# Delta rule: the clip bound's maxima turned by TensorE, the block inverse kept without negation, three of four block chunks loaded before the fourth is stored, and the last eight outputs drained in one batch

## The chip, the cores and the metric

One core of a Trainium2 chip. The metric is the time of one launch on the device, in microseconds (us). Its engines have names of their own in the profile: PE is TensorE (PEld its weight loads), DVE is VectorE, ACT is ScalarE, POOL is GpSimd, SP is SyncE, which here only issues DMAs. SPq rows are what SP's queue does. The 16 DMA engines of the core serve all DMAs. Each engine runs its own instructions in order and waits on semaphores for the others.

## The reference

Two layers on x of 4 x 1024 tokens of 128. The first (attention over the heads of one token, and a gated product of FP4 values) and the second's mixture of experts are not touched here. The change is in the second layer's gated delta rule, 16 heads of 64:

```python
def step(S, xs):
    kt, vt, qt, at, bt = xs
    v_old = jnp.einsum('bhij,bhj->bhi', S, kt)
    upd = vt - at[..., None] * v_old
    dS = upd[..., :, None] * kt[..., None, :]
    S = jnp.clip(at[..., None, None] * S + bt[..., None, None] * dS, -5.0, 5.0)
    ot = jnp.einsum('bhij,bhj->bhi', S, qt)
    return (S, ot)
...
y = ys.transpose(1, 0, 2, 3).reshape(B, T, C)
g = jax.nn.silu(jnp.einsum('btd,cd->btc', hidden_states, Wg) + bg)
out = jnp.einsum('btc,dc->btd', y * g, Wo)
```

## The kernel before

The recurrence over 1024 tokens is computed in blocks of 128 tokens. The 16 heads are worked off in 8 pairs (index c, from 0 to 7); a pair has 8 steps (index s, from 0 to 7), each 128 tokens of 2 heads of 4 sequences, so 8 instances. `run` (L1000) gives every engine the same series of steps: 8 "fill" steps, a loop of 7 rounds of 8 "main" steps, 8 "last" steps (pair 7), 8 "drain" steps and a "tail" step. Work is staged across steps: while the state of step n is worked on, keys and queries of step n + 8 are projected, and values of step n + 2.

Inside a block of 128 tokens the delta rule needs the inverse of a unit lower triangular matrix of 128 x 128 for each instance. It is built from 32 x 32 blocks on the diagonal. Four steps' `lower` matrices (8 instances x 4 blocks x 4 steps = 128 blocks, one to a partition) make a group, so there are 16 groups. A group's path:

- Step s = 3 or 7: DVE writes `lower` (L1920), SP stores it to `lower_d` (L1163), waits for its landing, and loads the 32 x 32 blocks of four steps into `blocks_l` (L1175).
- Step s = 0 or 4: ACT copies them turned to `blocks_x` (L1461); POOL then inverts all 128 in 30 rounds of two short operations (L1233, L1235), half in this step and half in the next. On ACT the copy stands behind `q_cols` (L1446), `full_prod` (L1450) and `v_cols` (L1454).
- Step s = 2 or 6: when POOL is done (semaphore `blocks_inverted`), ACT turns the result back into `blocks_l` (L1420, negated) and negates `blocks_x` in place (L1422). SP waits for both and stores them to `dinv_d` (L1106, two DMAs), and before it loads what this step needs from there (`corner`, L1133, and `inv_t`, L1136) it waits until both have landed.

In every step PE fills in the larger blocks of the inverse by products with `corner` and `lower_b` (L1556, L1623, L1668, L1700), then forms `w` (L1735), `u` (L1567, L1570), the outputs (L1593, L1596) and the state (L1608). L1556 is the first reader of the `corner` that SP loaded in the step before. L1668 is the last reader of the old one.

The clip at 5 is proved not to act rather than applied: bounds of the state are scanned over a pair (`clip_scan`, L1958, L1960, at the end of s = 7) and leave one maximum on each of 64 partitions (`worst`). In s = 0 of the next pair, SP stores these to memory (L1082), waits, and loads them as a row (L1085), both at the head of its step; DVE takes the maximum of the row and compares (`clip_verdict`, L1855, L1857), and POOL reads the flag (L1274) and runs an exact path if it was exceeded.

An output of step n goes to memory (`y_d`, L1094) and comes back 8 steps later (`y_in`, L1187), after the pair's flag, to be multiplied with Wo (L1679) and added to X (L1911). In the 8 drain steps only that is left: load, 4 products, add, with one buffer `y_in`, so the next load waits for the products of the last. After them one DMA writes all of X to the output (L1986).

SP's queue is in order. In a main step it issues, one behind the other: the verdict's two (s = 0 only), `decay` (L1073), `y_d` (L1094), `gamma` (L1099), `dinv_d` (L1106, s = 2 or 6), `lower_b` (L1111), gate (L1115), `q_cols_d` (L1121), `corner`, `inv_t`, `y_in` (L1187), `v_cols` (L1144), `lower_d` (L1163), `k_rows_d` (L1167), `r_norm_d` (L1169), `blocks_l` (L1175, s = 3 or 7). `waited` (L1016) only counts a semaphore up after a wait; SP's waits stand under that line.

Of the kernel before, what the change touches and what calls it, by code (L numbers as in the profile page):

```python
# [11 lines left out]
P = 128  # L12
# [3 lines left out]
def build_program(  # L16
# [35 lines left out]
    with ExitStack() as ctx:  # L52
# [714 lines left out]
        worst_d = nc.dram_tensor("worst_d", [NI * GROUPS, 1], F32).ap()  # L767
# [61 lines left out]
        worst_row = sb1("worst_row", [1, NI * GROUPS])  # L829
# [65 lines left out]
        s_tw = sem("worst_row_loaded")  # L895
        s_turn = sem("blocks_turned")
        s_neg = sem("blocks_negated")
# [61 lines left out]
        P6, P7 = banks[S6], banks[S7]  # L959
        EXT = P + HALO  # L960
# [14 lines left out]
        class Step:  # L975
            def __init__(self, c, s, stage):
# [10 lines left out]
                self.load_y_on = main or last or drain or (fill and s == NS - 1)  # L987
                self.check_on = (main or last or drain) and s == 0
# [88 lines left out]
        def sync_step(z):  # L1077
            sp, c, s, n, a, m, b1 = nc.sync, z.c, z.s, z.n, z.a, z.m, z.b1
            if z.check_on:
                sp.wait_ge(s_worst, c + 1)  # L1080
                waited(sp)
                sp.dma_start(worst_d, worst[0:NI * GROUPS, 0:1]).then_inc(s_tw, 16)  # L1082
                sp.wait_ge(s_tw, 32 * c + 16)
                waited(sp)
                sp.dma_start(worst_row[:], worst_d.rearrange("p o -> o p")).then_inc(s_tw, 16)  # L1085
            if z.kq_on:
                sp.wait_ge(s_pm, nth(a - 1, 2))
                waited(sp)
# [49 lines left out]
            if z.load_y_on:  # L1138
                load_y(sp, z)
            if z.vg_on:  # L1140
# [18 lines left out]
            if z.kq_on:  # L1159
# [10 lines left out]
                if s % 4 == 3:  # L1170
                    sp.wait_ge(s_st_low, nth(a, 16))
                    sp.wait_ge(s_st_x, 32 * (z.next_group + 1))
                    waited(sp)
                    src = lower_d[c + 1, s - 3:s + 1]
                    sp.dma_start(blocks_l[:], src.rearrange("q i e -> (q i) e")[:, 0:BL * P]  # L1175
                                 .rearrange("i (r y) -> i r y", y=P)[:, :, 0:BL]).then_inc(s_ld_blocks, 16)

        def load_y(sp, z):
            sp.wait_ge(s_op, nth(z.n))
# [5 lines left out]
            if z.check_on or z.fill:  # L1185
                sp.dma_start(w_o[:], wo_d[0 if z.fill else z.c]).then_inc(s_wo, 16)
            sp.dma_start(y_in[:], y_d.rearrange("c p b (s t) -> c s p b t", t=P)[0 if z.fill else z.c, z.s]).then_inc(s_ld_y, 16)  # L1187
# [28 lines left out]
        def invert_blocks(z):  # L1216
# [9 lines left out]
            if piece == 0:  # L1226
                pool.wait_ge(s_turn, z.group + 1)
                waited(pool)
                then(g.memset(diagonal(blocks_x), -1.0))
# [152 lines left out]
        def scalar_step(z):  # L1382
# [58 lines left out]
            if z.kq_on:  # L1441
# [4 lines left out]
                x.activation(q_cols[:, s], q_cols[:, s], ACT.Silu).then_inc(s_silq, 1)  # L1446
            if z.solve_on:
# [11 lines left out]
            if z.sub_on and s % 4 == 0:  # L1459
                act.wait_ge(s_ld_blocks, (z.group + 1) * 16)  # L1460
                x.activation(blocks_x[:], blocks_l[:].rearrange("p j i -> p i j"), ACT.Copy).then_inc(s_turn, 1)  # L1461
            if z.kq_on:
# [137 lines left out]
        def state_products(z):  # L1600
            pe, t_, s, n = nc.tensor, nc.tensor, z.s, z.n
            if z.out_on:
# [3 lines left out]
                if s < NS - 1:  # L1606
                    for h, b in PAIRED:
                        t_.matmul(P7[head(h), col(b, DH)], k_end[:, b, h, :], u_tok[:, HP * b + h, :], start=True, stop=True)  # L1608
                t_.transpose(P7[0:NI * GROUPS, 2 * P:3 * P], u_bound[:], ident[:]).then_inc(s_ds, 1)

# [27 lines left out]
        def keys_turned(z):  # L1638
            pe, t_, n, a = nc.tensor, nc.tensor, z.n, z.a
            if z.kq_on:  # L1640
                if z.out_on:
                    pe.wait_ge(s_state, nth(n))
                    pe.wait_ge(s_bt, nth(n))
                else:
# [26 lines left out]
        def out_projection(z):  # L1671
            pe, t_, c, s, n = nc.tensor, nc.tensor, z.c, z.s, z.n
            if z.proj_on:
                if s < 2:
                    pe.wait_ge(s_wo, (c + 1 + s) * 16)
                pe.wait_ge(s_xadd, nth(n - 1))
                pe.wait_ge(s_ld_y, nth(n - 1, 16))
                for b in range(B):
                    last = t_.matmul(PC[:, 0, col(b)], y_in[:, b, :], w_o[:], start=True, stop=True)  # L1679
# [44 lines left out]
        def w_product(z):  # L1724
            pe, t_, n, a, b1, nx = nc.tensor, nc.tensor, z.n, z.a, z.b1, z.sb % 2
            if z.solve_on:
# [3 lines left out]
                else:  # L1730
                    pe.wait_ge(s_state, nth(n))
                    pe.wait_ge(s_bt, nth(n))
                pe.wait_ge(s_inve[2], nth(b1))
# [172 lines left out]
        def add_projection(z):  # L1906
            dve, v, s, n = nc.vector, nc.vector, z.s, z.n
            if z.proj_on:
                dve.wait_ge(s_op, nth(n))
                xs = X[:].rearrange("p (b s) d -> p s b d", s=NS)[:, z.sp]  # L1910
                v.tensor_tensor(xs, xs, PC[:, 0].rearrange("p (b d) -> p b d", b=B), ALU.add).then_inc(s_xadd, 1)  # L1911
# [126 lines left out]
```

## Time and profile before

| | us |
|---|---|
| median of 3 runs | 2847.59 (2838.71 to 2857.29) |
| the profiled execution | 2842.73 |
| its span, first to last instruction | 2841.1 |
| mean granted clock of PE, share of full speed | 0.834 |

The three runs lie 18.6 us apart, 0.65% of the median. The 8 pairs' steps stand between 1120 and 2770 us of the span. Before them are the first layer and the fill, behind them the drain. A timeline row has its start from the span's beginning, its duration, engine, line, operation, output<-inputs, and in brackets how long the engine had stood and for whom.

### The profile page before, as it was taken

To read this page: it belongs to the slowest core of one execution; us is meant where nothing else is said; L and a number is where in the kernel's file an instruction comes from. 1 tells how busy PE (TensorE), PEld (TensorE's weight loads), DVE (VectorE), ACT (ScalarE), POOL (GpSimd) and SP (SyncE) were. 2 spreads that over 40 slices of the span, in tenths; PEclk is the share of its full clock that TensorE was granted. 3 is DMA by queue.
4 is the path that set the end of the run, shared out by engine and by line. 5 is a ranking of instruction groups with operands and counts; after the bars stand their busy time and mean duration, and the time that the engine had idled before them with its cause. 6 is when DMAs were issued, how large, how long until landed. Compare 5 with 4: busy or idle time off the path is not lost.

```text
span 2841.1 us, 56860 instructions
## 1 busy us (share of the span) xinstructions
PE 2111.6 (74%) x19725; PEld 1702.3 (60%) x19725; DVE 1827.9 (64%) x2822; ACT 1541.1 (54%) x3075; POOL 1063.1 (37%) x1408
## 2 busy tenths in 40 slices
PE   3378777777777356888887887887887887887782
PEld 1255555555555244777776776776776776776672
DVE  6897898888761255666676666676665666665331
ACT  2166556657546355565665565666665665664220
POOL 0033343433433023543551552652551652562410
PEclk9799989989989557788888888898888897888765
DMA  3000000000001545665665665666576676765422
GB/s 102 0 1 1 1 1 1 1 1 1 1 1 38 123 100 134 162 155 154 175 169 139 163 162 143 165 163 159 157 160 149 159 168 151 164 154 144 106 67 68
DMA packets 664214, 288.63 MB, mean 102 GB/s; under 512 B 220898, under 2 KB 648882, under 8 KB 663858
## 3 DMA queue, kind: packets, MB, share of 16 engines
q1 hardware_dynamic: 663858, 284.33, 41.2%
q8 instruction: 169, 2.77, 0.4%
q14 instruction: 187, 1.53, 0.2%
HBM read 141.66 MB, written 142.65 MB: 100 GB/s over the span
## 4 chain that ended last, share of the span: by engine, by line
PE 29%; DVE 22%; issue 11%; DMA 11%; ACT 10%; SPq 9%; POOL 6%; POOLq 0%; ACTq 0%; DVEq 0%
DVE prod L643 6%; DMA corner<-dinv_d 5%; PE psum L1520 5%; PE psum L1570 4%; POOL blocks_x L1235 3%; DVE attn L645 3%; POOL block_prod L1233 3%; PE psum L499 2%; PE psum L480 2%; PE psum L1567 2%; PE psum L471 2%; DMA dinv_d<-blocks_l 2%; SPq L1133 2%; PE psum L1596 2%; DMA worst_d<-worst 1%
## 5 line engine op out<-in xcount | busy, mean ns | idle before, releaser
L280 POOL TENSOR_TENSOR moe_sum<-moe_sum,weighted 128x512 f32<-128x512 f32 x128 | 258.1, 2016 | 493.9 <-ACT weighted L355 491.6
L499 PEld LDWEIGHTS psum<-w_all,hidden 128*128 128x128 f32 x2048 | 253.4, 195 | 76.4 <-issue 75.4
L480 PE MATMUL psum<-xn2T,w_all 128*128 128x512 f32 x512 | 265.5, 632 | 37.4 <-ACT hidden L339 37.4
L499 PE MATMUL psum<-w_all,hidden 128*128 128x128 f32 x2048 | 254.7, 279 | 15.4 <-ACT hidden L339 15.4
L1235 POOL TENSOR_TENSOR blocks_x<-blocks_x,block_prod 128x30 f32<-128x30 f32 (+14 forms) x480 | 248.9, 519 | 39.7 <-POOL block_prod L1233 2.4
L1253 POOL TENSOR_TENSOR rhs<-k_tok,neg_gamma 128x512 f32<-128x512 f32 x64 | 67.8, 1059 | 483.4 <-PE psum L1570 483.0
L1233 POOL TENSOR_TENSOR block_prod<-blocks_l,blocks_x 128x30 f32<-128x30 f32 (+14 forms) x480 | 226.1, 471 | 36.4
L339 ACT ACTIVATE hidden<-psum,b_t 128x512 f32<-128x512 f32 x256 | 173.0, 691 | 67.3 <-PE psum L480 66.4
L1520 PE MATMUL psum<-xn2T,w_kq 128*128 128x262 f32 x448 | 174.4, 556 | 35.8 <-DVE pmat L1935 35.8
L1570 PE MATMUL psum<-rhs,inv_t 128*128 128x64 f32 x1024 | 195.7, 374 | 0.0
L1570 PEld LDWEIGHTS psum<-rhs,inv_t 128*128 128x128 f32 x1024 | 195.3, 292 | 0.0
L355 ACT ACTIVATE weighted<-psum,combine 128x128 f32<-128x128 f32 x480 | 136.9, 368 | 104.9 <-PE psum L499 104.9
L1799 DVE TENSOR_REDUCE u_bound<-u_tok 128x64 f32<-128x512 f32 x64 | 43.9, 686 | 216.1 <-ACT u_tok L1393 216.1
L1808 DVE SCALAR_TENSOR_TENSOR k_cols<-psum,conv_kq,k_cols 128x512 f32<-128x512 f32 x192 | 143.6, 748 | 48.1 <-ACT k_cols L1398 44.2
L1466 ACT ACTIVATE decay<-decay,bias_s 128x128 f32<-128x128 f32 x512 | 156.4, 388 | 31.8 <-DVE bias_s L1892 29.1
L643 DVE TENSOR_TENSOR prod<-score,qkv 128x2048 f32<-128x2048 f32 x32 | 173.1, 5409 | 0.0
L1556 PE MATMUL psum<-corner,lower_b 32*32 32x32 f32 x2048 | 52.2, 206 | 159.8 <-DMA corner<-dinv_d 154.3
L1393 ACT ACTIVATE u_tok<-psum 128x512 f32<-128x512 f32 x64 | 38.2, 597 | 237.9 <-PE psum L1570 237.9
L480 PEld LDWEIGHTS psum<-xn2T,w_all 128*128 128x128 f32 x512 | 94.7, 204 | 112.7 <-issue 52.8
L1808 DVE SCALAR_TENSOR_TENSOR v_cols<-psum,conv_vg,v_cols 128x512 f32<-128x512 f32 x192 | 143.1, 745 | 26.3 <-ACT v_cols L1428 24.0
L1520 PEld LDWEIGHTS psum<-xn2T,w_kq 128*128 128x128 f32 x448 | 122.1, 286 | 63.3 <-DVE pmat L1935 37.5
L1556 PEld LDWEIGHTS psum<-corner,lower_b 32*32 32x32 f32 x2048 | 46.3, 121 | 173.7 <-issue 173.7
(258 smaller groups left out, 5217.7 us busy)
## 6 DMA issues: line engine op xcount, KB each, us to landing
decay<-g_d SPq DMA_DIRECT2D x65, 512.0 KB, 8.9
lower_d<-lower SPq DMA_DIRECT2D x64, 512.0 KB, 3.9
lower_b<-lower_d SPq DMA_DIRECT2D x64, 512.0 KB, 5.6
y_in<-y_d SPq DMA_DIRECT2D x73, 256.0 KB, 3.3
q_cols_d<-q_cols SPq DMA_DIRECT2D x64, 256.0 KB, 5.5
k_rows_d<-k_tok SPq DMA_DIRECT2D x64, 256.0 KB, 3.3
gamma<-gamma_d SPq DMA_DIRECT2D x128, 128.0 KB, 4.5
v_gate_d<-gate SPq DMA_DIRECT2D x64, 256.0 KB, 5.8
```

Of the source, the lines that this page charges most:

```text
L280: g_.tensor_tensor(moe_sum[:], moe_sum[:], weighted[:, n % 2], ALU.add).then_inc(s_acc, 1)
L339: a.activation(hidden[:, e % 3, k, :], H1_BANKS[u % 3][:, :], ACT.Gelu, bias=b1_t[:, u:u + 1]).then_inc(s_hg, 1)
L355: last = a.activation(dst[:, i, :], src[:, i * P:(i + 1) * P], ACT.Copy, scale=combine[:, m % 2, i, e:e + 1])
L480: t_.matmul(H1_BANKS[u % 3][:, :], w1_all[:, e, k * P:(k + 1) * P], xn2T[:, m * GTOK:(m + 1) * GTOK], start=True, stop=True).then_inc(s_h1, 1)
L499: last = t_.matmul(bank[:, i * P:(i + 1) * P], hidden[:, e % 3, k, i * P:(i + 1) * P], w2_all[:, e * HT + k, :], start=(k == 0), stop=(k = ...
L643: link(v.tensor_tensor(prod[:, i % 2, :].rearrange("p (h d g) -> p h d g", h=HEADS0, d=DH0), p.to_broadcast(wide), x_v.to_broadcast(wide), ...
L1233: then(g.tensor_tensor(prod, blocks_l[:, j, j + 1:BL][:, :, None].to_broadcast([P, m, j]), blocks_x[:, j, 0:j][:, None, :].to_broadcast([P ...
L1235: then(g.tensor_tensor(blocks_x[:, j + 1:BL, 0:j], blocks_x[:, j + 1:BL, 0:j], prod, ALU.subtract))
L1466: last = x.activation(decay[:, s % 2, i, :], decay[:, s % 2, i, :], ACT.Exp, bias=bias_s[:, i:i + 1])
L1520: last = t_.matmul(extended(bank_pair)[:, 2 * j:2 * j + 2, :], w, x_s[:, 2 * j:2 * j + 2, s * P - HALO:(s + 1) * P], start=True, stop=True)
L1570: last = t_.matmul(P7[:, col(HP * b + h, DH)], inv_t[:, sl, h * B + b, :], rhs[:, sl, h, b, 0, :], start=False, stop=(b == B - 1 and h == ...
L1808: v.scalar_tensor_tensor(out=dst, in0=extended(bank_pair)[:, :, k:k + P], scalar=at, in1=dst, op0=ALU.mult, op1=ALU.add).then_inc(chain if ...
```

## The change

- **Verdict.** The round trip through memory is gone. PE turns `worst` (64 x 1) into a row of PSUM, before it turns `u_bound` in s = 0 (`worst_turned`), and DVE reduces from there. PE's next writer of that bank waits for the reduction (`worst_of_all`).
- **Negation.** ACT's copy into `blocks_x` negates, the diagonal is set to 1 instead of -1, and the turn back copies plainly. ACT's second operation is gone. SP stores `blocks_x` as soon as POOL is done, behind `decay` and ahead of `y_d`, and `blocks_l` when ACT has turned it.
- **Loading.** In s = 3 or 7 the blocks of the three earlier steps are loaded ahead of the `v_cols` store, the fourth's as before; ACT's copy of them in s = 0 or 4 moves ahead of `full_prod`.
- **End.** The 8 last `y_d` blocks are loaded together into `pmat` (not read any more by then) and Wo's rows into `w_kq`; products alternate between two PSUM banks; X is written in 8 DMAs, each behind its addition.

```diff
 def sync_step(z):
-            if z.check_on:
-                sp.wait_ge(s_worst, c + 1)
-                waited(sp)
-                sp.dma_start(worst_d, worst[0:NI * GROUPS, 0:1]).then_inc(s_tw, 16)
-                sp.wait_ge(s_tw, 32 * c + 16)
-                waited(sp)
-                sp.dma_start(worst_row[:], worst_d.rearrange("p o -> o p")).then_inc(s_tw, 16)
...
+            if z.sub_on and s % 4 == 2:
+                sp.wait_ge(s_subx, z.group + 1)
+                waited(sp)
+                sp.dma_start(dinv_d[0, z.group], blocks_x[:]).then_inc(s_st_x, 16)
             if z.out_on:
                 sp.wait_ge(s_y, nth(n))
...
             if z.sub_on and s % 4 == 2:
-                sp.wait_ge(s_neg, z.group + 1)
+                sp.wait_ge(s_turned, z.group + 1)
                 waited(sp)
-                for j, src in ((0, blocks_x), (1, blocks_l)):
-                    sp.dma_start(dinv_d[j, z.group], src[:]).then_inc(s_st_x, 16)
+                sp.dma_start(dinv_d[1, z.group], blocks_l[:]).then_inc(s_st_x, 16)
...
             if z.load_y_on:
                 load_y(sp, z)
+            if z.kq_on and s % 4 == 3:
+                sp.wait_ge(s_st_low, nth(a - 1, 16))
+                sp.wait_ge(s_st_x, 32 * (z.next_group + 1))
+                waited(sp)
+                load_blocks(sp, lower_d[c + 1, s - 3:s], 0)
...
                 if s % 4 == 3:
                     sp.wait_ge(s_st_low, nth(a, 16))
-                    sp.wait_ge(s_st_x, 32 * (z.next_group + 1))
                     waited(sp)
-                    src = lower_d[c + 1, s - 3:s + 1]
...
+                    load_blocks(sp, lower_d[c + 1, s:s + 1], 3)
 def load_y(sp, z):
-            sp.wait_ge(s_op, nth(z.n))
+            if z.drain:
+                if z.s == 0:
+                    sp.wait_ge(s_o, nth(z.n - 1))
+            else:
+                sp.wait_ge(s_op, nth(z.n))
...
-            sp.dma_start(y_in[:], y_d.rearrange("c p b (s t) -> c s p b t", t=P)[0 if z.fill else z.c, z.s]).then_inc(s_ld_y, 16)
+            sp.dma_start(pmat[:, z.s, 0:B, :] if z.drain else y_in[:],
+                         y_d.rearrange("c p b (s t) -> c s p b t", t=P)[0 if z.fill else z.c, z.s])\
+              .then_inc(s_ld_last if z.drain else s_ld_y, 16)
 def scalar_step(z):
-                x.activation(blocks_l[:], blocks_x[:].rearrange("p i x -> p x i"), ACT.Copy, scale=-1.0).then_inc(s_turned, 1)
-                act.wait_ge(s_turned, z.group + 1)
-                x.activation(blocks_x[:], blocks_x[:], ACT.Copy, scale=-1.0).then_inc(s_neg, 1)
+                x.activation(blocks_l[:], blocks_x[:].rearrange("p i x -> p x i"), ACT.Copy).then_inc(s_turned, 1)
...
+def worst_turned(z):
+            pe, t_ = nc.tensor, nc.tensor
+            if z.check_on:
+                pe.wait_ge(s_worst, z.c + 1)
+                waited(pe)
+                t_.transpose(WORST, worst[0:NI * GROUPS, 0:1], ident[0:NI * GROUPS, 0:NI * GROUPS]).then_inc(s_tw, 1)
...
 def out_projection(z):
+                if z.at_end:
+                    pe.wait_ge(s_xadd, nth(n - 2))
+                    pe.wait_ge(s_ld_last, 16 * (NS + 1))
...
 def clip_verdict(z):
-            dve.wait_ge(s_tw, 32 * (c + 1))
-            v.tensor_reduce(worst_all[:], worst_row[:], AX_X, ALU.max).then_inc(s_wmax, 1)
+            dve.wait_ge(s_tw, c + 1)
+            v.tensor_reduce(worst_all[:], WORST, AX_X, ALU.max).then_inc(s_wmax, 1)
...
-            sp.wait_ge(s_xadd, nth(NC * NS + NS))
-            sp.dma_start(out.rearrange("b (s p) d -> p (b s) d", p=P), X[:]).then_inc(s_end, 16)
-            sp.wait_ge(s_end, 16)
+            for s in range(NS):
+                sp.wait_ge(s_xadd, nth(NC * NS + s + 1))
+                sp.dma_start(out.rearrange("b (s p) d -> s p b d", p=P)[s],
+                             X[:].rearrange("p (b s) d -> p s b d", s=NS)[:, s]).then_inc(s_end, 16)
+            sp.wait_ge(s_end, 16 * NS)
```

SP's queue in a main step with s = 2, before, with the semaphores that an instruction waits for in brackets (`blocks_negated` is ACT's second operation):

```order
L1073 DMA decay<-g_d 128x8x128
L1094 ISA [waits y_ready,y_stored]
L1094 DMA y_d<-y_out 512x1x128
L1099 ISA [waits state_ready]
L1106 ISA [waits blocks_negated]
L1106 DMA dinv_d<-blocks_x 128x1024
L1106 DMA dinv_d<-blocks_l 128x1024
L1109 ISA [waits inverse_products1]
```

The same place after the change (`blocks_inverted` is POOL's last step, `blocks_turned_back` ACT's one copy):

```order
L1073 DMA decay<-g_d 128x8x128
L1086 ISA [waits blocks_inverted]
L1086 DMA dinv_d<-blocks_x 128x1024
L1091 ISA [waits y_ready,y_stored]
L1091 DMA y_d<-y_out 512x1x128
L1096 ISA [waits state_ready]
L1102 ISA [waits blocks_turned_back]
L1102 DMA dinv_d<-blocks_l 128x1024
L1105 ISA [waits inverse_products1]
```

SP's wait for POOL has moved ahead of the `y_d` store and so ahead of everything else of that step; the second store stays where it was.

ACT in a main step with s = 4, before:

```order
L1446 ACTIVATE q_cols<-q_cols 128x512 [waits q_conv_done]
L1450 ACTIVATE full_prod<-psum 64x512 [waits inverse_products1]
L1454 ACTIVATE v_cols<-v_cols 128x512 [waits v_conv_done]
L1456 ACT_TABLE_LOAD
L1458 ACTIVATE log_norm_sq<-norm_sq 128x8 [waits norm_sq_ready]
L1461 ACTIVATE blocks_x<-blocks_l 128x1024 [waits blocks_loaded]
L1466 ACTIVATE decay<-decay,bias_s 128x128 [waits decay_exponents_masked,decay_bias_ready]
```

And after:

```order
L1454 ACTIVATE q_cols<-q_cols 128x512 [waits q_conv_done]
L1457 ACTIVATE blocks_x<-blocks_l 128x1024 [waits blocks_loaded]
L1461 ACTIVATE full_prod<-psum 64x512 [waits inverse_products1]
L1465 ACTIVATE v_cols<-v_cols 128x512 [waits v_conv_done]
L1467 ACT_TABLE_LOAD
```

The copy, with its wait for the load, now stands ahead of `full_prod`, which PE waits for, and no longer ahead of the `decay` exponentials.

## Rows read from the trace of the kernel before

**Rows 1.** Page: the chain that ended last, by engine.

```profile
PE 29%; DVE 22%; issue 11%; DMA 11%; ACT 10%; SPq 9%; POOL 6%; POOLq 0%; ACTq 0%; DVEq 0%
```

**Rows 2.** Waits of all engines: who waited for whom, total us, times, longest.

```profile
PE psum L1556 <- DMA corner<-dinv_d: 154.3, 57, 6.6
...
DVE worst_all L1855 <- DMA worst_row<-worst_d: 49.3, 9, 9.2
```

**Rows 3.** ACT timeline: u_tok of steps 0, 1, 4, 5.

```profile
2176.82 0.60 ACT L1393 ACTIVATE u_tok<-psum 128x512 f32<-128x512 f32 x1 [3.79 <-PE psum L1570]
...
2207.70 0.60 ACT L1393 ACTIVATE u_tok<-psum 128x512 f32<-128x512 f32 x1 [2.10 <-PE psum L1570]
...
2286.09 0.60 ACT L1393 ACTIVATE u_tok<-psum 128x512 f32<-128x512 f32 x1 [3.75 <-PE psum L1570]
...
2309.91 0.60 ACT L1393 ACTIVATE u_tok<-psum 128x512 f32<-128x512 f32 x1 [4.04 <-PE psum L1570]
```

**Rows 4.** DVE timeline: the verdict in that step s = 0.

```profile
2191.12 0.21 DVE L1855 TENSOR_REDUCE worst_all<-worst_row 1x1 f32<-1x64 f32 x1 [7.69 <-DMA worst_row<-worst_d]
```

**Rows 5.** PE timeline: that step s = 0; the end of step 4.

```profile
2193.62 1.94 PE L1668 MATMUL psum<-corner,lower_b 64*64 64x64 f32 x16 [8.14 <-DVE inv_t L1971]
...
2199.50 1.22 PE L1700 MATMUL psum<-inv_t,full_prod 64*64 64x64 f32 x16
...
2204.09 0.69 PE L1556 MATMUL psum<-corner,lower_b 32*32 32x32 f32 x32 [0.67 <-DMA corner<-dinv_d]
...
2304.20 0.69 PE L1556 MATMUL psum<-corner,lower_b 32*32 32x32 f32 x32 [2.46 <-DMA corner<-dinv_d]
```

**Rows 6.** SP's own waits, total us, times, longest.

```profile
SPq L1016 <- ACT blocks_x L1422: 53.7, 16, 11.9
```

**Rows 7.** Groups of ACT: busy us, mean ns, idle before and its releaser.

```profile
L1420 ACT ACTIVATE blocks_l<-blocks_x 128x1024 f32<-128x1024 f32 x16 | 32.0, 2000 | 13.7 <-POOLq L1238 13.7
...
L1422 ACT ACTIVATE blocks_x<-blocks_x 128x1024 f32<-128x1024 f32 x16 | 16.9, 1057 | 0.5
```

**Rows 8.** SP timeline, a step s = 2.

```profile
2244.13 0.34 SPq L1106 DMA_DIRECT2D dinv_d<-blocks_l  x1
...
2247.12 0.63 SPq L1121 DMA_DIRECT2D q_cols_d<-q_cols  x1
2248.26 1.50 SPq L1133 DMA_DIRECT2D corner<-dinv_d  x2
```

**Rows 9.** DMA issues: times, KB each, median us to landing.

```profile
y_d<-y_out SPq DMA_DIRECT2D x64, 256.0 KB, 2.9
...
dinv_d<-blocks_x SPq DMA_DIRECT2D x16, 512.0 KB, 2.7
dinv_d<-blocks_l SPq DMA_DIRECT2D x16, 512.0 KB, 4.2
...
out_dram<-X SPq DMA_DIRECT2D x1, 2048.0 KB, 8.7
```

**Rows 10.** ACT timeline, a step s = 4.

```profile
2296.63 0.59 ACT L1450 ACTIVATE full_prod<-psum 64x512 f32<-64x512 f32 x1
...
2299.94 1.98 ACT L1461 ACTIVATE blocks_x<-blocks_l 128x1024 f32<-128x1024 f32 x1
...
2304.28 0.60 ACT L1470 ACTIVATE w_cols<-psum 128x512 f32<-128x512 f32 x1
```

**Rows 11.** Timeline of all engines: the end.

```profile
2773.90 1.21 DVE L1960 TENSOR_REDUCE worst<-bound_t 64x1 f32<-64x1024 f32 x1
...
2784.73 0.18 POOL L1274 TENSOR_TENSOR flag<-within,no 1x1 int32<-1x1 int32 x1 [35.63 <-DVE within L1857]
2788.44 0.37 SPq L1186 DMA_DIRECT2D w_o<-wo_d  x1
...
2792.23 2.05 PE L1679 MATMUL psum<-w_o,y_in 128*128 128x128 f32 x8 [15.73 <-DMA y_in<-y_d]
...
2832.02 0.40 SPq L1986 DMA_DIRECT2D out_dram<-X  x1
```

More of the change, by code:

```diff
@@ L894, in build_program @@
         s_op = sem("out_projection_done")
[L895 removed]
+        s_tw = sem("worst_turned")
         s_turn = sem("blocks_turned")
[L897 removed]
+        s_ld_last = sem("last_rows_loaded")
         s_turned = sem("blocks_turned_back")
@@ L959, in build_program @@
         P6, P7 = banks[S6], banks[S7]
+        WORST = P7[0:1, 3 * P:3 * P + NI * GROUPS]
         EXT = P + HALO
@@ L987, in __init__ @@
                 self.load_y_on = main or last or drain or (fill and s == NS - 1)
+                self.drain, self.at_end = drain, stage == "tail" or (drain and s > 0)
                 self.check_on = (main or last or drain) and s == 0
@@ L1185, in load_y @@
             if z.check_on or z.fill:
-                sp.dma_start(w_o[:], wo_d[0 if z.fill else z.c]).then_inc(s_wo, 16)
-            sp.dma_start(y_in[:], y_d.rearrange("c p b (s t) -> c s p b t", t=P)[0 if z.fill else z.c, z.s]).then_inc(s_ld_y, 16)
+                sp.dma_start(w_kq[:, 0, :] if z.drain else w_o[:], wo_d[0 if z.fill else z.c])\
+                  .then_inc(s_ld_last if z.drain else s_wo, 16)
+            sp.dma_start(pmat[:, z.s, 0:B, :] if z.drain else y_in[:],
+                         y_d.rearrange("c p b (s t) -> c s p b t", t=P)[0 if z.fill else z.c, z.s])\
+              .then_inc(s_ld_last if z.drain else s_ld_y, 16)
         def gpsimd_masks(pool):
@@ L1228, in invert_blocks @@
                 waited(pool)
-                then(g.memset(diagonal(blocks_x), -1.0))
+                then(g.memset(diagonal(blocks_x), 1.0))
             for j in SUB_SPLIT[piece]:
@@ L1446, in scalar_step @@
                 x.activation(q_cols[:, s], q_cols[:, s], ACT.Silu).then_inc(s_silq, 1)
+            if z.sub_on and s % 4 == 0:
+                act.wait_ge(s_ld_blocks, (z.group + 1) * 32)
+                x.activation(blocks_x[:], blocks_l[:].rearrange("p j i -> p i j"), ACT.Copy, scale=-1.0).then_inc(s_turn, 1)
             if z.solve_on:
@@ L1458, in scalar_step @@
                 x.activation(log_norm_sq[:], norm_sq[:], ACT.Ln).then_inc(s_ln1, 1)
[L1459 to L1462, printed above, removed]
                 act.wait_ge(s_bias, nth(a))
@@ L1643, in keys_turned @@
                     pe.wait_ge(s_bt, nth(n))
+                    if z.check_on:
+                        pe.wait_ge(s_wmax, z.c + 1)
                 else:
@@ L1673, in out_projection @@
             if z.proj_on:
-                if s < 2:
+                if s < 2 and not z.at_end:
                     pe.wait_ge(s_wo, (c + 1 + s) * 16)
-                pe.wait_ge(s_xadd, nth(n - 1))
-                pe.wait_ge(s_ld_y, nth(n - 1, 16))
+                if z.at_end:
+                    pe.wait_ge(s_xadd, nth(n - 2))
+                    pe.wait_ge(s_ld_last, 16 * (NS + 1))
+                else:
+                    pe.wait_ge(s_xadd, nth(n - 1))
+                    pe.wait_ge(s_ld_y, nth(n - 1, 16))
                 for b in range(B):
-                    last = t_.matmul(PC[:, 0, col(b)], y_in[:, b, :], w_o[:], start=True, stop=True)
+                    y, w = (pmat[:, z.sp, b, :], w_kq[:, 0, :]) if z.at_end else (y_in[:, b, :], w_o[:])
+                    last = t_.matmul(PC[:, s % 2 if z.at_end else 0, col(b)], y, w, start=True, stop=True)
                 last.then_inc(s_op, 1)
@@ L1732, in w_product @@
                     pe.wait_ge(s_bt, nth(n))
+                    if z.check_on:
+                        pe.wait_ge(s_wmax, z.c + 1)
                 pe.wait_ge(s_inve[2], nth(b1))
@@ L1910, in add_projection @@
                 xs = X[:].rearrange("p (b s) d -> p s b d", s=NS)[:, z.sp]
-                v.tensor_tensor(xs, xs, PC[:, 0].rearrange("p (b d) -> p b d", b=B), ALU.add).then_inc(s_xadd, 1)
+                v.tensor_tensor(xs, xs, PC[:, s % 2 if z.at_end else 0].rearrange("p (b d) -> p b d", b=B), ALU.add).then_inc(s_xadd, 1)
         def lower_matrix(z):
```

12 lines of the change are left out of this document (8 added, 4 removed).

## The prediction

> **What bounds the kernel now.** I read the page's chain first, then the waits, then timelines of single steps. In the chain no engine has a third [rows 1]: PE has 29%, DVE 22%, DMA 11%, SP's queue 9%. So it is a relay in which each engine waits for another, and what an edit is worth depends on who is last at its place. Three places are touched.
>
> The waits name two of them [rows 2]. PE stands 154.3 us in 57 steps before L1556, for the `corner` load: this is how most steps end. DVE stands 49.3 us in 9 places for the row of maxima that goes through memory. The longest of these, 9.2 us, is the drain's; 40.1 us are left for eight steps s = 0, 5.0 each.
>
> What a verdict does to a step is seen in one pair. Its step s = 0 lasts from 2176.82 to 2207.70, 30.9 us; its step s = 4, with the same work but the verdict, from 2286.09 to 2309.91, 23.8 us [rows 3]. DVE stood 7.69 us [rows 4], PE behind it 8.14 us, and PE's next groups ran slowly: 16 products of L1668 took 1.94 us, and L1700, six us on, 1.22 [rows 5]. In return PE hardly waited for `corner` at the end of that step, 0.67 us, where step 4 shows 2.46 [rows 5]. So part of the time is given back at once.
>
> In the steps s = 2 and 6 the chain runs over ACT's two block operations, the stores and `corner`. SP stands 53.7 us in 16 places for the second operation [rows 6]. POOL is late for the first in only 5 of 16 groups, by 13.7 us in all [rows 7].
>
> The last place is the end: from the maxima at 2773.90 to the last DMA [rows 11], 67 us in which hardly two things run side by side.
>
> **The change part by part.** The sum is made against the profiled execution, 2842.7 us, which is 4.9 under the median of the runs, 2847.6.
>
> *The drain.* Before: the maxima are ready at 2773.90 + 1.21 = 2775.1, and the span ends at 2841.1, so 66.0 us. After, in order: PE's turn and DVE's two operations on 64 numbers, 0.9 (the reduction of 64 numbers took 0.21 [rows 4]; the turn has no row of its own, and I bound it by 0.2 and, by L1556's 32 small products, 0.69). From POOL's flag to SP's load 2788.44 - 2784.73 = 3.7 us, unchanged [rows 11]. Then 2 MB in eight loads back to back: X's one DMA of 2 MB took 8.7 us [rows 9], which I take, with 0.4 for the weights ahead of them; had they to follow one another, each as the 256 KB store's 2.9 us, it would be 23. Then eight products of 2.05 us at the level at which they ran after standing 15.7 us [rows 11], 16.4; at double the clock 8.2. L1668 to L1700 show that PE comes back after some six us [rows 5], so the first three at 2.05 and the rest at about 1.2: 12.2. The last addition, 0.7, now with nothing beside it: 512 elements, by DVE's 1.21 for 1024 [rows 11]. The last store, 256 KB, 2.9 and an issue of 0.6 [rows 8, 9]. Together 0.9 + 3.7 + 9.1 + 12.2 + 0.7 + 3.5 = 30.1. Gain 35.9, of which I take 34; from 25 (PE at the low level throughout, loads 6 us longer) to 40.
>
> Here a rule speaks against the change. X left in one DMA of 2 MB in 8.7 us, and now in eight of 256 KB, of which the like took 2.9 [rows 9]. "DMA: Bandwidth & Descriptors" in the Trainium skill (Rules for kernel authors) advises to gather small transfers into one large, since each has a fixed cost; laid end to end, eight would cost 23 and the drain would gain some 20 instead of 34. But seven of them leave while PE works on the next block, and only the last is behind everything, which is why the row's 2.9 and not eight times it stands in the sum.
>
> *The verdict.* The standing of 5.0 us per step goes, and with it SP's two issues at the head of the queue. PE's new turn waits for maxima that DVE wrote before `u_bound`, for which PE waits anyway; queued behind it are the turn of `u_bound` and then `state`, by well under a microsecond. DVE's reduction costs what it did. What is late next is `corner`: in step 4 PE stands 2.46 for it, in step 0 only 0.67 [rows 5], so up to 1.8 of the 5.0 is given back. Between 3.2 and 5.0 I take 4.2: 8 x 4.2 = 34; bounds 26 and 40 (by the two steps of rows 3 it could be 7.1 each, 57, but DVE's standing there was above the mean).
>
> *The negation.* ACT's second operation, 1.06 us, goes 16 times [rows 7], and everything that ACT does later in that step comes sooner. At the stores: `blocks_l` left at 2244.13 and took 4.2 beside `blocks_x`, so it landed at 2248.3, and `corner` was issued at 2248.26 [rows 8, 9]. Alone it should take the 2.7 of the first store, and leave 1.06 sooner. Then SP's own queue is late: `q_cols_d` was out at 2247.12 + 0.63 = 2247.75, 0.5 ahead of `corner`. So `corner` gains 1.06 at least and 1.06 + 0.5 = 1.57 at most. I take 1.3: 16 x 1.3 = 21; bounds 17 and 25. The wait of SP for POOL now has the `y_d` store, `gamma` and `corner` behind it; POOL's being early in 11 of 16 groups hides it.
>
> *The moved copy and the loads.* ACT's copy starts at 2296.63 instead of 2299.94 [rows 10], 3.3 sooner, and POOL with it, so of POOL's 13.7 us of lateness I take half, 7 (0 to 13.7). `full_prod` is 1.98 later, and PE's L1700 with it; but ACT's work up to `w_cols` at 2304.28 is the same in sum, and PE stands for `corner` until 2304.20 [rows 5, 10]. I take 0, with half a microsecond each way, 16 x 0.5 = 8. That cover goes if `corner` comes sooner. The second load is one more issue of SP, under 0.7 [rows 8], 16 times, up to 11 us, while SP is on its way to waiting for the step's output: 0. That three chunks land sooner is worth something only if ACT waits for them, and the copy of rows 10 has no standing before it: 0.
>
> Sum: 34 + 34 + 21 + 7 = 96. 2842.7 - 96 = 2746.7, and on the scale of the median 2751.6: 2752.
>
> **The rivals.**
>
> *Hidden behind `corner`.* The load that ends most steps takes the place of what is removed. For it: 57 standings [rows 2]. Against it: in s = 2 `corner` itself is issued sooner, and in s = 0 PE was behind DVE. Then the verdict gives 8 x 1.8 = 14, the negation half, 10, POOL nothing, the drain 30: 54, so 2794.
>
> *PE's clock.* Standing shorter, PE stays at the higher of its two levels (1.2 and 2.4 GHz). Rows 5 show a standing of 8.14 and then the low level for some six us. If each of 24 changed steps is spared some 1.5 us of slow products beyond the sum, 36 more go: 2716.
>
> *Slower: SP waits for POOL at the head of s = 2 and 6.* Everything else of that step is queued behind it, up to the `corner` that the next step waits for. It decides when POOL ends later than `blocks_l` is turned today by 96/16 = 6.0 us per group. At 8 us, 16 x 8 = 128 is lost against 34 + 34: 2908. Against it: 13.7 us of lateness in 16 groups now [rows 7], and POOL's start 3.3 us sooner.
>
> *It doesn't load a step sooner.* In the code the three chunks are loaded in the same step, ahead of three stores, and the fourth as late as before, with ACT now reaching its wait 3.3 us earlier. If ACT stands those 3.3 us, 16 x 3.3 = 53 of the gain is lost: 2805. Against it: the copy has no standing before it today [rows 10].
>
> **How the numbers follow.** Forecast 0.65, hidden 0.16, clock 0.12, late load 0.05, slower 0.02. The bounds of the sum: least 25 + 26 + 17 + 0 - 8 - 11 = 49, most 40 + 40 + 25 + 14 + 8 = 127, so 2799 to 2721 on the median's scale. The range takes in the hidden case and most of the clock's: 2712 to 2803. Faster by over 1% (below 2819; a measurement here tells about 1% from no change) is all of forecast and clock and nearly all of the hidden and late-load cases: 0.94. Same 0.04, slower 0.02.
>
> **What would show it.** Right: no DVE standing before `worst_all`; steps s = 0 about as long as s = 4; 16 operations of ACT fewer; `corner` of s = 2 issued behind `q_cols_d` and no longer at the landing of `blocks_l`; from the last maxima to the end some 30 us. Wrong: SP standing long for POOL in s = 2, ACT standing before the moved copy, or as much more standing for `corner` as the verdict's 40 us that went.

## The result and the profile after

| | us |
|---|---|
| before, median of 4 runs beside the changed kernel | 2847.4 |
| changed, median of 4 runs (lowest to highest) | 2776.9 (2772.1 to 2787.0) |
| ratio, 95% interval | 0.9756 (0.9714 to 0.9798) |
| span of the profiled execution, granted clock of PE | 2770.4, 0.847 |

The kernel is 70.6 us faster (57 to 81 by the interval) where 96 were forecast. Line numbers from here on are the changed kernel's, or the experiment's. The page's chain, against [rows 1]:

```profile
PE 31%; DVE 22%; issue 12%; SPq 9%; DMA 9%; ACT 9%; POOL 8%; POOLq 0%; ACTq 0%; DVEq 0%
```

It is still a relay. The waits, against [rows 2, 7]:

```profile
PE psum L1563 <- DMA corner<-dinv_d: 179.1, 57, 6.1
ACT blocks_l L1430 <- POOLq L1248: 14.3, 5, 4.9
DVE worst_all L1882 <- PE psum L1627: 0.4, 1, 0.4
```

DVE's 49.3 us for the maxima are gone. PE stands 24.8 us longer for `corner` than before, and POOL is as late as it was (13.7 us before). SP's own waits, against [rows 6], and two more of before:

```profile
SPq L1016 <- DVE y_out L1849: 299.9, 46, 15.7
...
SPq L1133 <- DMA dinv_d<-blocks_l: 6.3, 12, 1.6
```

After:

```profile
SPq L1016 <- DVE y_out L1876: 216.6, 43, 15.7
SPq L1016 <- POOLq L1248: 81.0, 16, 13.0
...
SPq L1129 <- DMA dinv_d<-blocks_l: 26.5, 14, 4.3
```

SP now stands for POOL at the head of steps 2 and 6, and ahead of `corner` for the landing of the inverse's second half, 26.5 us, where before it stood 6.3.

The copy that moved ahead of `full_prod` on ACT left a mark too. PE's waits for `full_prod`, before and after:

```profile
PE psum L1700 <- ACT full_prod L1450: 5.1, 2, 4.9
```

```profile
PE psum L1725 <- ACT full_prod L1461: 20.7, 16, 2.3
```

The end, against [rows 11], first in DVE's timeline:

```profile
2740.75 1.21 DVE L1987 TENSOR_REDUCE worst<-bound_t 64x1 f32<-64x1024 f32 x1
```

and in PE's, the turn of the maxima and the eight blocks' products in one go:

```profile
2742.07 0.26 PE L1627 MATMUL psum<-ident,worst 64*1 64x64 f32 x1 [4.27 <-issue]
...
2756.76 10.18 PE L1704 MATMUL psum<-w_kq,pmat 128*128 128x128 f32 x64 [12.32 <-DMA pmat<-y_d]
```

From the last maxima, 2740.75 + 1.21, to the span's end it is 28.4 us, against 66.0 before.

Where the time went is read from ACT's `u_tok`, one in each of the 64 steps. "Loop" is from the first to the last of them, "tail" from the last to the span's end; the columns add a step over the eight pairs.

| us | loop | tail | s=0 | 1 | 2 | 3 | 4 | 5 | 6 | 7 |
|---|---|---|---|---|---|---|---|---|---|---|
| before | 1640.8 | 76.2 | 247.5 | 195.3 | 218.9 | 188.1 | 209.3 | 188.5 | 211.5 | 181.7 |
| changed | 1607.5 | 39.3 | 225.9 | 188.9 | 211.5 | 192.4 | 203.8 | 194.5 | 205.1 | 185.4 |

The tail gave 36.9, the loop 33.3. The steps s = 0, the first of each pair, stand out: 24.1 us in the first two pairs and 30 to 32 in the next five. SP's timeline around the fourth pair's first step shows why (its `u_tok` is at 1724.84):

```profile
1720.61 0.47 SPq L1178 DMA_DIRECT2D blocks_l<-lower_d  x1
1721.33 2.12 SPq L1145 DMA_DIRECT2D v_gate_d<-v_cols  x1
...
1728.76 0.36 SPq L1178 DMA_DIRECT2D blocks_l<-lower_d  x1
1733.60 0.42 SPq L1073 DMA_DIRECT2D decay<-g_d  x1
...
1737.28 0.40 SPq L1107 DMA_DIRECT2D lower_b<-lower_d  x1
1738.09 4.93 SPq L1111 DMA_DIRECT2D v_gate_d<-gate  x1
1743.43 0.64 SPq L1117 DMA_DIRECT2D q_cols_d<-q_cols  x1
1744.29 1.58 SPq L1129 DMA_DIRECT2D corner<-dinv_d  x2
```

DVE no longer waits, but SP is held: the issue of the gate's store, 0.41 us in most steps, takes 4.93, and `corner` is behind it.

### The profile page after: what moved, and what is told of

Same layout as the page of the kernel before. It is cut to its first block, busy times and chain, and to the rows that moved or that the text cites. A ratio compares the mean times of both kernels' runs of the same rounds, so it can differ in the third digit from the quotient of the medians.

```text
span 2770.4 us, 56904 instructions
## 1 busy us (share of the span) xinstructions
PE 2085.9 (75%) x19734; PEld 1681.3 (61%) x19734; DVE 1835.7 (66%) x2822; ACT 1525.4 (55%) x3059; POOL 1069.3 (39%) x1408
## 4 chain that ended last, share of the span: by engine, by line
PE 31%; DVE 22%; issue 12%; SPq 9%; DMA 9%; ACT 9%; POOL 8%; POOLq 0%; ACTq 0%; DVEq 0%
DVE prod L643 6%; DMA corner<-dinv_d 6%; PE psum L1577 5%; PE psum L1527 5%; POOL blocks_x L1245 3%; POOL block_prod L1243 3%; PE psum L1574 3%; DVE attn L645 3%; PE psum L499 3%; PE psum L480 2%; DMA dinv_d<-blocks_l 2%; SPq L1111 2%; PE psum L471 2%; SPq L1129 2%; PE psum L1603 2%
## 5 line engine op out<-in xcount | busy, mean ns | idle before, releaser
L280 POOL TENSOR_TENSOR moe_sum<-moe_sum,weighted 128x512 f32<-128x512 f32 x128 | 263.7, 2060 | 489.3 <-ACT weighted L355 487.0
L1243 POOL TENSOR_TENSOR block_prod<-blocks_l,blocks_x 128x30 f32<-128x30 f32 (+14 forms) x480 | 226.0, 471 | 36.4
L1563 PE MATMUL psum<-corner,lower_b 32*32 32x32 f32 x2048 | 55.8, 213 | 180.5 <-DMA corner<-dinv_d 179.1
```

The lines of the kernel that those rows point to most:

```text
L280: g_.tensor_tensor(moe_sum[:], moe_sum[:], weighted[:, n % 2], ALU.add).then_inc(s_acc, 1)
L1243: then(g.tensor_tensor(prod, blocks_l[:, j, j + 1:BL][:, :, None].to_broadcast([P, m, j]), blocks_x[:, j, 0:j][:, None, :].to_broadcast([P ...
```

## The experiments

Ratios are to runs of the kernel before on the same chip; a ratio times 2847.4 is a time on the scale above. The kernel before has medians of 2853.4 to 2863.5 us on the experiments' four chips, so differences of some 10 us between ratios from two chips are read with care, even where the intervals lie apart. One warning on single profiles comes from drain_only: nothing in its loop was edited, yet its loop is 1661.7 us, 20.9 longer than in the profile of before (its first steps 260.7 against 247.5). Sums over steps of one profile are read here only beside the ratios.

**The parts, each alone.**

```diff
-                sp.dma_start(worst_d, worst[0:NI * GROUPS, 0:1]).then_inc(s_tw, 16)
...
+                t_.transpose(WORST, worst[0:NI * GROUPS, 0:1], ident[0:NI * GROUPS, 0:NI * GROUPS]).then_inc(s_tw, 1)
```

> The kernel before with one part of the change: the maxima of the bound are turned by PE, the two SP transfers are gone. Theory A (the terms of the prediction hold, and the early load eats some 25 us): 34 us shorter than before, ratio about 0.988, and the gate's store in the first step of each pair issues as in the kernel before (11.5 us over 8 steps). Theory B (what DVE no longer stands is stood by PE for `corner`, since SP's gate store issues slowly as soon as the step's head is short): 10 to 18 us shorter, ratio about 0.994 to 0.9965, with PE's wait for `corner` larger than the 154.3 us of before, and the gate's store issuing in 25 us over 8 steps.

Measured: 0.9792 (0.9758 to 0.9825), 59 us (50 to 69). More than either theory. PE's wait for `corner` did rise, to 164.9 us, but the gate's store issued in 6.9 us over the eight first steps (11.5 before). The steps s = 0 fell from 247.5 to 206.0 us, the tail to 67.9. The fourth pair's first step, of before (`u_tok` at 1755.31):

```profile
1759.62 0.56 SPq L1082 DMA_DIRECT2D worst_d<-worst  x1
1765.71 0.27 SPq L1085 DMA_DIRECT2D worst_row<-worst_d  x1
1766.36 0.42 SPq L1073 DMA_DIRECT2D decay<-g_d  x1
...
1775.92 1.40 SPq L1133 DMA_DIRECT2D corner<-dinv_d  x2
```

and of verdict_only (`u_tok` at 1746.31):

```profile
1751.17 0.41 SPq L1072 DMA_DIRECT2D decay<-g_d  x1
...
1761.36 1.38 SPq L1125 DMA_DIRECT2D corner<-dinv_d  x2
```

`decay` goes out 4.9 instead of 11.1 us into the step, `corner` 15.1 instead of 20.6. But it is not the queue that moved `corner`. In all first steps of the loop, in both kernels, SP is early again at `lower_b` and stands 1.7 to 3.3 us for PE's last products with the old `corner`. These are what moved, in the same two steps:

```profile
1770.96 1.94 PE L1668 MATMUL psum<-corner,lower_b 64*64 64x64 f32 x16 [4.91 <-DVE inv_t L1971]
```

```profile
1757.41 1.11 PE L1673 MATMUL psum<-corner,lower_b 64*64 64x64 f32 x16
```

Before, they began 15.7 us into the step, after PE had stood for a DVE that stood 4.72 us for the row of maxima; in verdict_only 11.1 us into it, without a wait. So the way was the prediction's, from DVE over PE to `lower_b` and `corner`. PE's time over the eight first steps, before and in verdict_only:

```profile
sum 247.48, PE 185.21; mean PE 23.15
```

```profile
sum 205.98, PE 175.16; mean PE 21.89
```

Of the 41.5 us, 31.5 are standing that went and 10.0 are products that ran faster: the mean granted clock in these steps rose from 0.78 to 0.83. The tail's 8.3 comes on top.

```diff
-                x.activation(blocks_x[:], blocks_x[:], ACT.Copy, scale=-1.0).then_inc(s_neg, 1)
...
+                sp.dma_start(dinv_d[0, z.group], blocks_x[:]).then_inc(s_st_x, 16)
```

> The kernel before with one part of the change: the block inverse without negation, its first half stored as soon as POOL is done. Theory A: 21 us shorter (16 times 1.3), ratio 0.9926, `corner` of the third step no longer waits for the landing of the second store. Theory B (that store lands 5.3 us after its issue instead of 2.7, because five other transfers are in flight): 12 to 15 us shorter, ratio about 0.995, and SP still stands for the landing ahead of `corner`, some 4 us in 14 steps.

Measured: 1.0035 (1.0009 to 1.0061), slower by 10 us (3 to 17). SP's waits:

```profile
SPq L1015 <- POOLq L1240: 100.4, 16, 13.9
...
SPq L1135 <- DMA dinv_d<-blocks_l: 28.5, 13, 4.2
```

Theory B's reason, the late landing, is seen, but not its gain of 12 to 15 us.

```diff
-            sp.dma_start(out.rearrange("b (s p) d -> p (b s) d", p=P), X[:]).then_inc(s_end, 16)
...
+            sp.dma_start(pmat[:, z.s, 0:B, :] if z.drain else y_in[:],
```

> The kernel before with one part of the change: the last eight steps drained in one batch, the output stored in eight pieces. Both theories: 34 to 37 us shorter, ratio 0.987 to 0.988; the last first-reads of the loop stay where they are in the kernel before, and the stretch from the last maxima to the end still holds the two transfers of the maxima (some 6 us more than the 28.4 us of the changed kernel). Rival (the loads of the last rows collide with the last stores of the loop): under 28 us.

Measured: 0.9886 (0.9840 to 0.9933), 32 us (19 to 46). The tail fell from 76.2 to 47.6, by 28.6; the maxima's two transfers are still in it.

The changed kernel without its load; ACT's copy is back behind the logarithm too, which the cut doesn't show:

```diff
-                load_blocks(sp, lower_d[c + 1, s - 3:s], 0)
...
-                    load_blocks(sp, lower_d[c + 1, s:s + 1], 3)
+                    load_blocks(sp, lower_d[c + 1, s - 3:s + 1], 0)
```

> The changed kernel with the load of the blocks put back: all four chunks in one transfer behind the last lower store, and ACT's copy behind the logarithm, as before. Theory A (the early load delays the v store and what stands behind it, 10 us or more): 10 to 25 us faster than the changed kernel, so 0.967 to 0.972 of the kernel before, and the steps of the fourth and eighth chunk 10 us shorter in sum. Theory B (the load is neutral, the other terms were mis-sized): within 5 us of the changed kernel, ratio 0.974 to 0.978, and the gate's store in the first step still issues slowly. Rival C (the load is what helps, as the corresponding rival of the prediction had it): slower than the changed kernel by 10 us or more.

Measured: 0.9723 (0.9693 to 0.9754). 9 us faster than the changed kernel, but the intervals overlap, so this run doesn't decide. Its first steps are shorter, 211.5 against 225.9; the steps of the fourth and eighth chunk, expected 10 us shorter in sum, are as long (377.3 and 377.8). PE stands only 0.3 us for `full_prod`, so the 9 us, if there, may be the copy's as well as the load's.

**Parts together.** verdict_and_drain puts the first and the third diff on the kernel before. late_stores_late_load adds the negation, with both stores where they were:

```diff
-                sp.dma_start(dinv_d[0, z.group], blocks_x[:]).then_inc(s_st_x, 16)
...
+                for j, src in ((0, blocks_x), (1, blocks_l)):
+                    sp.dma_start(dinv_d[j, z.group], src[:]).then_inc(s_st_x, 16)
```

> The kernel before with two parts of the change: maxima turned by PE, end drained in one batch; the negation, the place of the inverse's stores and the load of the blocks as before. If the parts add up (verdict alone 0.979, drain alone 0.989): 0.968, which is below the changed kernel's 0.976. Rival (the drain or the verdict needs the other parts): 0.974 or more.

> Verdict, drain and the inverse without negation, but both halves of the inverse stored where they were before (behind gamma); the load of the blocks as before. It differs from all_but_load by the place of the first store alone, and from verdict_and_drain by the negation alone. Theory A (SP's wait for POOL at the head of the third and seventh step is what eats the negation's gain): 0.960 to 0.964, some 15 to 25 us faster than all_but_load and faster than verdict_and_drain. Theory B (the negation is worth nothing wherever the store stands, as `corner` then waits for the second store's landing and POOL's inverse ends no sooner): 0.966 to 0.972, like verdict_and_drain.

Measured: 0.9734 (0.9713 to 0.9755) and 0.9714 (0.9688 to 0.9740). Verdict and drain together give 76 us (70 to 82), as much as the whole change. The sum that was expected, 0.968, is not reached: alone they gave 59 and 32, together 91. The tails do add up, 8.3 + 28.6 against 37.3, so the gap lies in the loop, whose code is that of verdict_only. The size of a single part is therefore known to some 15 us only. The negation adds nothing that can be told from none, with late stores here or with the early one in all_but_load: Theory B. SP's waits of late_stores_late_load:

```profile
SPq L1016 <- ACT blocks_l L1423: 34.4, 16, 10.8
...
SPq L1126 <- DMA dinv_d<-blocks_l: 17.8, 16, 2.5
```

SP stands 19.3 us less for ACT than before [rows 6], and 11.5 more for the landing. Theory A's 0.960 to 0.964 is missed, and all_but_load, with the early store, has 0.9723: SP's wait for POOL has no price that can be told from none.

**`corner` ahead of the stores.** On the changed kernel, and on late_stores_late_load:

```diff
                 sp.dma_start(lower_b[:], lower_rows(z.cm, z.sm)).then_inc(s_ld_lower, 16)
+                if s % 4 != 2:
+                    load_inverses(sp, z)
                 sp.wait_ge(s_gate, nth(m))
```

> The changed kernel with one edit: SP issues the loads of `corner` and `inv_t` right behind that of `lower_b`, ahead of the stores of the gate and of the queries, in all steps but the third and seventh of a pair. Theory A (corner's place in SP's queue sets the step, so the gate's slow issue and the wait for the queries cost PE time): PE's wait for `corner` falls from 179 us to under 100, the first steps of pairs fall from 29 to 25 us, and the time falls by 40 to 100 us (ratio 0.94 to 0.962). Theory B (the six loads only take the slow issue's place, or the queries arrive late): within 15 us of the changed kernel.

> late_stores_late_load with the same edit as corner_early. Theory A: 40 to 100 us faster than late_stores_late_load. If the early load and the early store each cost what the first batch hints at (9 and 10 us), also some 20 us faster than corner_early. Theory B: within 15 us of late_stores_late_load.

Measured: 0.9596 (0.9570 to 0.9622), 46 us faster than the changed kernel, and 0.9537 (0.9507 to 0.9567), 50 faster than its own base, measured beside it. PE's wait for `corner` fell from 179.1 us, not to under 100 as expected, but to

```profile
PE psum L1569 <- DMA corner<-dinv_d: 132.8, 46, 6.6
```

So `corner`'s place in SP's queue does bound the steps. Theory A holds in the time: the steps 1, 3, 5 and 7 fell from 761.2 to 701.7 us in sum. But in the steps s = 0 of corner_early, 224.3 us, nothing was gained. There the slow issue is `corner`'s own (fifth pair):

```profile
1932.01 0.42 SPq L1073 DMA_DIRECT2D decay<-g_d  x1
...
1937.23 0.40 SPq L1107 DMA_DIRECT2D lower_b<-lower_d  x1
1937.84 4.51 SPq L1176 DMA_DIRECT2D corner<-dinv_d  x2
```

The delay goes with the place behind `decay`, not with the instruction.

> corner_early with one edit: all four chunks of the blocks are loaded in one transfer behind the last lower store, as in the kernel before; ACT's copy stays at its new, earlier place and the first half of the inverse is stored early. Theory A (the load a step sooner costs: the v store behind it issues 2 us later, so the last quarter and the next pair's `decay` go out 3 to 4 us later and the first steps lengthen): 0.952 to 0.956, 10 to 20 us faster than corner_early, first steps 26 to 27 us in the mean instead of 28. Theory B (it is the early store that costs the 16 us between corner_early and corner_early_late_load): 0.957 to 0.962, as corner_early.

The diff is the load's, as shown for all_but_load, on corner_early; ACT's copy stays early. Measured: 0.9485 (0.9460 to 0.9509), by the ratios 32 us faster than corner_early, the intervals apart. The two ran on different chips; their medians as measured, 2718.3 and 2735.5 us, lie 17 apart. On corner_early's own chip corner_early_late_load, with the early store and the copy taken back as well, was 17 us faster by the ratios. So Theory A holds, the load a step sooner costs time when `corner` is early; how much, 17 to 32 us, is open. The first steps show it: 211.6 us in sum here, 224.3 in corner_early. In the profiles of all seven kernels that turn the maxima on PE and load late they last 206.0 to 219.0 us, in the four that load early 224.3 to 230.6. But the steps 2, 4 and 6 go the other way, 662.0 us here against 638.7, and 645.6 in all_but_load against 620.4 in the changed kernel; why is open. This is the fastest kernel of the study, 5.1% below the kernel before and by the ratios 2.8% below the changed one.

```diff
                 sp.dma_start(lower_b[:], lower_rows(z.cm, z.sm)).then_inc(s_ld_lower, 16)
-                if s % 4 != 2:
-                    load_inverses(sp, z)
+                if z.sub_on and s % 4 == 2:
+                    sp.wait_ge(s_st_x, 32 * (z.group + 2))
+                load_inverses(sp, z)
```

> corner_early_late_load with the third and seventh step treated as the others: SP waits for the landing of the inverse's stores right behind the load of `lower_b`, loads `corner` and `inv_t`, and stores the gate and the queries after. Theory A (fewer transfers in flight let the second half of the inverse land in some 3 us instead of 5.3, and `corner` goes out 1 to 3 us sooner in 16 steps): 0.938 to 0.949, 15 to 45 us faster than corner_early_late_load. Theory B (the landing takes as long, SP just waits there): within 10 us of it.

Measured: 0.9542 (0.9516 to 0.9567), as its base: Theory B. SP's wait for the landing, 24.5 us in the base:

```profile
SPq L1166 <- DMA dinv_d<-blocks_l: 77.0, 16, 8.2
```

Steps 2 and 6 fell by 14.6 us in sum and steps 3 and 7 rose by 15.6.

**Why the issue behind `lower_b` is slow.** The first run leaves out POOL's branch to the exact path:

```diff
-            with pool.If(ok < 1):
-                clipped_path(pool, c)
```

> corner_early without POOL's branch: the exact path for clipped states is left out, POOL reads the flag and goes on. Theory A (POOL's jump over that code, during which its instructions are fetched while `decay` is in flight, is what makes SP's fifth issue of a first step take 4 to 5 us): that issue takes under 1.5 us in all first steps, these fall from 28 to 25 us, 20 to 30 us faster than corner_early, 0.949 to 0.953. Theory B (it is not POOL): the slow issue stays in pairs 2 to 6, and POOL's earlier start gives at most 10 us.

Measured: 0.9542 (0.9518 to 0.9566), by the ratios 15 us faster than corner_early, the intervals just apart, but on another chip; the medians as measured, 2732.3 and 2735.5 us, are 3 apart, so a gain in the loop is not shown. The tail is 4.9 shorter (33.7 against 38.6). The slow issue stays: `corner`'s two loads hold SP for 2.7 to 7.3 us in all 14 first and fifth steps of the loop's seven pairs. So the slow issue is not due to POOL's branch.

```diff
-            if z.kq_on:
-                sp.wait_ge(s_pm, nth(a - 1, 2))
-                waited(sp)
-                load_decay(sp, c + 1 + (s + 1) // NS, (s + 1) % NS)
+            if s % 4 == 2:
+                load_next_decay(sp, z)
...
+            if s % 4 != 2:
+                load_next_decay(sp, z)
```

> corner_early (so with the load of the blocks a step sooner) with one edit: except in the third and seventh step, SP issues the next step's `decay` behind `corner` and `inv_t` instead of at the head of the step. Theory A (`decay` takes 9 to 10 us in all pairs but one, and what is issued less than some 6 us behind it lands late; the early load is what pushed `decay` to within 4 us of `lower_b` in the first steps): the issue behind `lower_b` falls from 4 to 6 us to under 2 in the first and fifth steps, `lower_b` lands in 4 to 6 us instead of 8 to 12, the first steps last 24 to 26 us instead of 28, and the time falls by 20 to 60 us against corner_early: 0.939 to 0.953. Theory B (the slow issue belongs to the stretch behind the blocks' load, whatever is in flight): the issue behind `lower_b` stays slow, within 10 us of corner_early. Theory C (`decay` then lands too late for POOL's mask at the head of the next step): slower than corner_early, with POOL standing for `decay`.

Measured: 0.9709 (0.9684 to 0.9733), 32 us slower than corner_early. Theory C by the time, Theory A by the cause: `corner`'s two loads now hold SP for 1.2 to 1.5 us in all 14 first and fifth steps, but the first steps did not shorten (28.7 us in the mean). What is slow is what now stands behind `decay` (fifth pair):

```profile
1965.05 1.23 SPq L1183 DMA_DIRECT2D corner<-dinv_d  x2
1966.48 3.23 SPq L1186 DMA_DIRECT2D inv_t<-dinv_d  x4
1970.08 0.40 SPq L1073 DMA_DIRECT2D decay<-g_d  x1
1970.88 1.55 SPq L1114 DMA_DIRECT2D v_gate_d<-gate  x1
...
1975.29 3.14 SPq L1140 DMA_DIRECT2D v_gate_d<-v_cols  x1
```

The v store's issues take 142.8 us in the loop's 56 steps, in corner_early 61.3. The next users come late, POOL for `decay` and PE for `conv_kq` (31.0 of whose 57.1 us stand ahead of the loop, as 31.4 do in the changed kernel):

```profile
POOL decay L1268 <- DMA decay<-g_d: 366.1, 31, 31.6
...
PE psum L1538 <- DMA conv_kq<-conv_d: 57.1, 8, 31.0
```

In corner_early, POOL stood for `decay`:

```profile
POOL decay L1261 <- DMA decay<-g_d: 101.3, 19, 17.3
```

## Why the prediction was right, and where not

2776.9 us lies inside the range, and drain and verdict, which were to give most, gave all of it as far as can be told. But the time is 25 us above the forecast's 2752 and 17 below the 2794 of the rival "hidden behind `corner`": the negation's and POOL's terms came to nothing, the verdict gave more than its term, and that these misses partly cancel is luck.

- *The drain*, 34: right. The tail, in which the sum counts the maxima's turn, is 36.9 us shorter; 28.6 with the drain alone, 32 (19 to 46) by its time. The 28.4 us from the last maxima were forecast as 30.1. The 3.7 from POOL's flag to SP's load came as read from the rows. The loads took 10.2 us instead of 9.1 (2746.53 to 2756.76) and the 64 products 10.2 instead of 12.2: the granted clock was 0.50 for the first 5.2 us of them and 1.00 after. The Trainium skill's rule to gather small transfers ("DMA: Bandwidth & Descriptors", Rules for kernel authors), by which some 20 would have been left, did not decide: seven of the eight stores lie beside products or additions.
- *The verdict*, 34: right in mechanism, somewhat small. Without the tail's 8.3, which belongs to the drain's term, it is 51 alone, and 38 by verdict_and_drain less its tail's 37.3. In the profile the first steps gave 41.5, of which 31.5 are standing, near the 34. PE's standing for `corner` at the end of the loop's seven first steps grew from 11.4 to 15.6 us, 0.6 a step, where 0.8 was taken. What the sum left out, and priced only in a rival, are the 10.0 us of faster products.
- *The negation*, 21: this step failed. "Alone it should take the 2.7 of the first store" is wrong: the second half's store, issued at 1998.64 in one step 2, took 5.5 us, with `gamma`, `lower_b`, the gate and the queries in flight. So `corner` kept waiting for it, 26.5 us in 14 steps against 6.3 in 12 before. Its worth was nothing that can be told from none beside verdict and drain, and 10 us lost (3 to 17) alone.
- *POOL's lateness*, 7: failed. 14.3 us, as before; the half that was to go did not. POOL began the inverse 16.0 us into step 0 or 4 in the mean, instead of 20.4, but ended it 4.8 us into step 2 or 6, instead of 6.0. Where the rest went is open.
- *The moved copy and the loads*, 0: this failed in the mechanism; its price in the changed kernel is not shown. The 0 for the later `full_prod` was not borne out by the waits, 20.7 us in 16 places against 5.1 in 2, though no run isolates what that costs. "While SP is on its way to waiting for the step's output: 0" overlooked what stands behind the transfer. Its 3072 pieces of 128 bytes are in flight when the v store is issued, which then holds SP for 2 us and moves the last quarter's load, and behind it the next pair's `decay`, to 7.3 us into the step in the mean (4.7 in all_but_load). `lower_b` goes out at 12.3 in both. So in six of the seven first steps `decay` is only 3.7 to 4.8 us ahead of it, and in five of these the gate's store is held. With `corner` early, the load costs 17 to 32 us; with it late, 9 together with the copy, not told from none.
- In sum: 76 (70 to 82) for verdict and drain, and nothing that can be told from none for the rest: 70.6 (57 to 81) measured.

Of the rivals, "hidden behind `corner`" named a bound that is there, 46 us lay in that load's place in the queue, but not what it would do to the verdict, which gave more than 14. "PE's clock" came in part: PE is busy 25.7 us less in all (2111.6 and 2085.9), and the first steps alone 10.0 less in verdict_only; the sum had only the drain's part of it. "SP waits for POOL" came true as a wait (81.0 us) and not as a price: SP stood 70 us less for `y_out` behind it (216.6 and 49.2 at two lines, against 299.9 and 36.4). Of the signs, the vanished wait of DVE, the 16 operations fewer on ACT and the tail came. First steps as long as fifth ones did not, 225.9 against 203.8, nor did a `corner` that no longer waits for the landing in step 2.

## What to carry to other kernels

In a kernel that is fed by one in-order queue, find for each step what the critical load waits for last, an engine or what stands ahead of it in the queue, and price an edit by how far it moves that. Here it was PE's products in the first steps, and two stores ahead of `corner` in the steps 1, 3, 5 and 7. Loads that gate the next step go ahead of stores that the step does not wait for. Before a load is issued sooner, look at what is issued within its flight.

## What the hardware showed that was not expected

A DMA issue can hold SP for 4 to 7 us when a slow load is still in flight. In the loop of the changed kernel, leaving the second pair out, the gate's store behind `lower_b` took 4.3 us or more in all seven steps in which `lower_b` was issued less than 5.5 us behind `decay`; of the 41 steps with 7 us or more between, none took over 2.9. In the second pair, whose `decay` loads land sooner (below), 4.25 us between gave 0.78. Landings stretch alike; the fifth pair's first step of the changed kernel, DMA issues with KB and us from issue to landing:

```profile
decay<-g_d SPq DMA_DIRECT2D x1, 512.0 KB, 9.8
lower_b<-lower_d SPq DMA_DIRECT2D x1, 512.0 KB, 9.8
...
v_gate_d<-gate SPq DMA_DIRECT2D x1, 256.0 KB, 9.7
```

That what is issued behind `decay` lands late too fits the Trainium skill, "DMA: Bandwidth & Descriptors" (Queues, rings and completion order): each DMA engine takes a queue's descriptors in order.

And the same `decay` load takes 5.9 to 6.7 us for the eight chunks of the third pair's heads, 8.1 to 10.4 for all others in the loop; in all thirteen other kernels of this study, too, the same eight were faster than the other pairs' in the same step. In the code these loads differ from the other pairs' in the source address alone. Why is open; it was not tried, and neither was where in the DMA path the issue is held.
